# Differential attention: the probabilities are turned one step later, five units are in flight, and two row operations move to GpSimd

### Which function is being tuned?

```python
x = x + tanh(g_xattn[0]) * L0_xattn(layernorm(x), ctx_1024, ctx_1024, mask)
...
# L0_xattn
q1, q2 = (q[..., :DH], q[..., DH:])
k1, k2 = (k[..., :DH], k[..., DH:])
s1 = einsum('bhqd,bhkd->bhqk', q1, k1) * SCALE + attn_mask
s2 = einsum('bhqd,bhkd->bhqk', q2, k2) * SCALE + attn_mask
attn = softmax(s1) - lam * softmax(s2)
out = einsum('bhqk,bhkd->bhqd', attn, v)
rms = sqrt(mean(out * out, axis=-1, keepdims=True) + EPS)
out = out / rms * rms_scale
out = out * (1.0 - LAMBDA_INIT)
return out.transpose(0, 2, 1, 3).reshape(b, s, H * DH) @ W_o
```

### What does the change do?

- TensorE turns unit u-4 in step u instead of u-3; weighing, leaving, spreading and gathering follow one step later, and the projections' tasks are put in another order (the second Q at step 10, oT and out at 12 and 14, in the last batch at 11 and 13).
- Z, sums, maxima and coefficients hold five units instead of four, `second` three instead of two; the maxima wait for the turning of five units back.
- VectorE takes the reciprocals of the unit before after all four maxima instead of after two.
- The layer norm's rows (`xn`, batches 1 to 7) and the product of the heads' norm (`ON`) are made by GpSimd instead of VectorE; the first batch's rows stay on VectorE.
- The moments are taken at step 8 instead of 10, the layer norm's root at step 11 instead of 13, the context's split at step 12 instead of 10.

```diff
-    COPY, WEIGH, LEAVE, SPREAD, GATHER = 3, 7, 7, 8, 9
-    TAIL = 30
+    COPY, WEIGH, LEAVE, SPREAD, GATHER = 4, 8, 8, 9, 10
+    TAIL, DEPTH = 30, 5
...
-    second = sb("second", [P, 2, ST, S])
+    second = sb("second", [P, 3, ST, S])
...
-    small = sb("small", [P, 5 * S])
+    small = sb("small", [P, 3 * S])
...
-    Z = sb("Z", [P, 4, 2, ST, S])
+    Z = sb("Z", [P, DEPTH, 2, ST, S])
...
+        last = (11, 13) if b == B else (12, 14)
...
-            (8, "K", 2 * b + 3, b + 1), (10, "oT", b - 1, b - 1), (12, "out", b - 1, b - 1),
-            (14, "Q", 2 * b + 3, b + 1)) if 0 <= of < B and 16 * b + i >= 0]
+            (8, "K", 2 * b + 3, b + 1), (10, "Q", 2 * b + 3, b + 1), (last[0], "oT", b - 1, b - 1),
+            (last[1], "out", b - 1, b - 1)) if 0 <= of < B and 16 * b + i >= 0]
...
-        n, r = divmod(u - 13 - lag, HALF)
+        n, r = divmod(u - 14 - lag, HALF)
... (GpSimd)
+        def normalise(b):
+            pool.wait_ge(rstd_ready, b + 1)
+            pool.wait_ge(filled, FILLED["xT", b - 1])
+            for q in range(ST):
+                last = nc.gpsimd.tensor_scalar(xn[:, q, :], X[:, 2 * b + q, :], mv[:, q, 0:1], rstd[:, q:q + 1],
+                                               ALU.subtract, ALU.mult)
+            last.then_inc(xn_ready, 1)
...
-                wait(pool, turned, v - 1)
+                wait(pool, turned, v - 2)
...
+            for n in norms(u, 4):
+                heads = slice(n % 2 * HALF, n % 2 * HALF + HALF)
+                pool.wait_ge(rms_ready, 2 * n + 2)
+                if n > 1:
+                    pool.wait_ge(filled, FILLED["oT", n // 2 - 1])
+                nc.gpsimd.tensor_tensor(ON[:, :, heads, :], O[:, :, heads, :],
+                                        rms[:, :, heads].unsqueeze(3).to_broadcast([P, ST, HALF, DH]), ALU.mult)\
+                    .then_inc(on_ready, 1)
-            if i == 10 and b + 2 < B:
+            if i == 11 and b + 2 < B:
+                root(b + 2)
+            if i == 12 and b + 2 < B:
                 split_ctx(b + 2)
             if i == 13 and b + 2 < B:
-                root(b + 2)
+                normalise(b + 2)
... (VectorE)
-                wait(dve, turned, u - 3)
+                wait(dve, turned, u - DEPTH + 1)
...
-                    if m == 0 and u:
-                        recip(u - 1)
+                if u:
+                    recip(u - 1)
...
-            if i == 0 and b + 1 < B:
-                normalise(b + 1)
-            if i == 10 and b + 2 < B:
+            if i == 8 and b + 2 < B:
                 moments(b + 2)
...
-            for n in norms(u, 4):
-                heads = slice(n % 2 * HALF, n % 2 * HALF + HALF)
-                dve.wait_ge(rms_ready, 2 * n + 2)
-                if n > 1:
-                    dve.wait_ge(filled, FILLED["oT", n // 2 - 1])
-                nc.vector.tensor_tensor(ON[:, :, heads, :], O[:, :, heads, :],
-                                        rms[:, :, heads].unsqueeze(3).to_broadcast([P, ST, HALF, DH]), ALU.mult)\
-                    .then_inc(on_ready, 1)
```

More of the change, by code:

```diff
@@ L53, in differential @@
     Wo, OT = sb("Wo", [P, 2, DC, D], F32R), sb("OT", [P, 2, DC, S], F32R)
-    second = sb("second", [P, 2, ST, S])
+    second = sb("second", [P, 3, ST, S])
     O, sq, ON = sb("O", [P, ST, H, DH]), sb("sq", [P, ST, H, DH]), sb("ON", [P, ST, H, DH])
     oT = sb("oT", [P, S])
-    small = sb("small", [P, 5 * S])
+    small = sb("small", [P, 3 * S])
     rec = small[:, 0:64].rearrange("p (h m q) -> p h m q", h=H, m=2)
     ms, rms = (small[:, 64 + 32 * n:96 + 32 * n].rearrange("p (q h) -> p q h", q=ST) for n in range(2))
-    negmax, sums = (small[:, 128 + 16 * n:144 + 16 * n].rearrange("p (a m q) -> p a m q", a=4, m=2) for n in range(2))
-    coef = small[:, 160:168].rearrange("p (a q) -> p a q", a=4)
+    negmax, sums = (small[:, 188 + 20 * n:208 + 20 * n].rearrange("p (a m q) -> p a m q", a=DEPTH, m=2) for n in range(2))
+    coef = small[:, 228:238].rearrange("p (a q) -> p a q", a=DEPTH)
     stats = small[:, 168:180].rearrange("p (q k) -> p q k", q=ST)
@@ L227, in gpsimd @@
         root(1)
+        normalise(1)
         for u in range(1, UNITS + TAIL):
@@ L232, in gpsimd @@
                 pool.wait_ge(rec_ready, v + 1)
-                nc.gpsimd.tensor_tensor(coef[:, v % 4, :], rec[:, v % H, 1, :], sums[:, v % 4, 0, :], ALU.mult)\
+                nc.gpsimd.tensor_tensor(coef[:, v % DEPTH, :], rec[:, v % H, 1, :], sums[:, v % DEPTH, 0, :], ALU.mult)\
                     .then_inc(coef_ready, 1)
@@ L238, in gpsimd @@
                 pool.wait_ge(coef_ready, v + 1)
-                wait(pool, turned, v - 1)
+                wait(pool, turned, v - 2)
                 for q in range(ST):
-                    last = nc.gpsimd.tensor_scalar(second[:, v % 2, q, :], Z[:, v % 4, 1, q, :],
-                                                   coef[:, v % 4, q:q + 1], mem["minus_lambda"][:, v % H:v % H + 1],
+                    last = nc.gpsimd.tensor_scalar(second[:, v % 3, q, :], Z[:, v % DEPTH, 1, q, :],
+                                                   coef[:, v % DEPTH, q:q + 1], mem["minus_lambda"][:, v % H:v % H + 1],
                                                    ALU.mult, ALU.mult)
@@ L327, in turn @@
                     out = psT[u % 2][:, k * S + q * P:k * S + (q + 1) * P]
-                    nc.tensor.matmul(out, Z[:, u % 4, 0, q, k * P:(k + 1) * P], ident[:], is_transpose=True,
+                    nc.tensor.matmul(out, Z[:, u % DEPTH, 0, q, k * P:(k + 1) * P], ident[:], is_transpose=True,
                                      start=True, stop=False)
-                    last = nc.tensor.matmul(out, second[:, u % 2, q, k * P:(k + 1) * P], ident[:],
+                    last = nc.tensor.matmul(out, second[:, u % 3, q, k * P:(k + 1) * P], ident[:],
                                             is_transpose=True, start=False, stop=True)
@@ L414, in scalar @@
                         act.wait_ge(shifted, 4 * u + 2 * m + q + 1)
-                        last = nc.scalar.activation(Z[:, u % 4, m, q, :], Z[:, u % 4, m, q, :], ACT.Exp,
-                                                    bias=negmax[:, u % 4, m, q:q + 1], scale=-1.0,
-                                                    accum_out=sums[:, u % 4, m, q:q + 1])
+                        last = nc.scalar.activation(Z[:, u % DEPTH, m, q, :], Z[:, u % DEPTH, m, q, :], ACT.Exp,
+                                                    bias=negmax[:, u % DEPTH, m, q:q + 1], scale=-1.0,
+                                                    accum_out=sums[:, u % DEPTH, m, q:q + 1])
                 last.then_inc(exp_ready, 1)
@@ L443, in moments, with normalise_first @@
             last.then_inc(stats_ready, 1)
[L445 to L448, removed]
+        def normalise_first():
+            dve.wait_ge(rstd_ready, 1)
             for q in range(ST):
-                last = nc.vector.tensor_scalar(xn[:, q, :], X[:, 2 * b + q, :], mv[:, q, 0:1], rstd[:, q:q + 1],
+                last = nc.vector.tensor_scalar(xn[:, q, :], X[:, q, :], mv[:, q, 0:1], rstd[:, q:q + 1],
                                                ALU.subtract, ALU.mult)
@@ L479, in recip @@
             dve.wait_ge(exp_ready, u + 1)
-            nc.vector.reciprocal(rec[:, u % H], sums[:, u % 4]).then_inc(rec_ready, 1)
+            nc.vector.reciprocal(rec[:, u % H], sums[:, u % DEPTH]).then_inc(rec_ready, 1)
         moments(0)
         lower("k")
-        normalise(0)
+        normalise_first()
         lower("q")
@@ L501, in vector @@
                         nc.vector.tensor_tensor_reduce(
-                            Z[:, u % 4, m, q, :], psS[u % 2][m][:, q * S:(q + 1) * S], bias[:, u % MASKS, q, :],
-                            -1.0, FLT_MAX, ALU.add, ALU.min, negmax[:, u % 4, m, q:q + 1]).then_inc(shifted, 1)
-                    if m == 0 and u:
-                        recip(u - 1)
+                            Z[:, u % DEPTH, m, q, :], psS[u % 2][m][:, q * S:(q + 1) * S], bias[:, u % MASKS, q, :],
+                            -1.0, FLT_MAX, ALU.add, ALU.min, negmax[:, u % DEPTH, m, q:q + 1]).then_inc(shifted, 1)
+                if u:
+                    recip(u - 1)
             elif u == UNITS:
```

### Where does the old version spend its time?

How to read it: one execution, slowest core, us unless ns; L and a number is a source line. 1 busy time by engine, 2 the same in 40 slices (tenths; PEclk the granted TensorE clock), 3 DMA queues, 4 the chain that set the end, 5 groups by cost and what they waited for, 6 DMA issues and landing times.

```text
span 1020.5 us, 21437 instructions
## 1 busy us (share of the span) xinstructions
PE 902.8 (88%) x6695; PEld 711.5 (70%) x6695; DVE 742.6 (73%) x2630; ACT 648.3 (64%) x1877; POOL 478.6 (47%) x718
## 2 busy tenths in 40 slices
PE   3888999989998788889989999987989889889997
PEld 3667777767776567578856666774766666569987
DVE  4789999999999976465532322378887887876885
ACT  2778889899897752412213433236677777888874
POOL 2367777876776853237600020337142111037994
PEclk9699999999999899999989999989899999999999
DMA  8998987898789930612223232438654354114550
GB/s 189 222 199 171 195 208 172 195 192 196 176 180 175 281 115 1 220 65 104 78 77 96 93 124 70 101 67 172 128 101 65 56 146 68 33 38 140 186 187 31
DMA packets 106190, 135.53 MB, mean 133 GB/s; under 512 B 10272, under 2 KB 79840, under 8 KB 105952
## 3 DMA queue, kind: packets, MB, share of 16 engines
q1 hardware_dynamic: 96848, 119.88, 49.7%
q0 software_dynamic: 3072, 8.39, 2.8%
q10 hardware_dynamic: 6160, 5.90, 1.6%
HBM read 79.87 MB, written 16.52 MB: 94 GB/s over the span
## 4 chain that ended last, share of the span: by engine, by line
PE 39%; POOL 6%; DVE 6%; ACT 5%; issue 4%; DMA 1%; DVEq 0%; POOLq 0%; ACTq 0%
PE d_scores L901 7%; PE d_scores L805 6%; PE d_turned L817 4%; PE d_scores L1652 4%; PE d_summed L1589 4%; PE d_turned L917 3%; ACT p_Z L1845 3%; PE d_turned L1663 2%; POOL p_own L1543 2%; POOL p_wide L1543 2%; PE d_scores L1589 1%; DVE p_Z L2008 1%; PE d_scores L1640 1%; PE d_scores L909 1%; DVE x L1094 1%
## 5 line engine op out<-in xcount | busy, mean ns | idle before, releaser
L415 ACT ACTIVATE d_Z<-d_Z,d_small 128x256 f32<-128x256 f32 x512 | 253.5, 498 | 46.9 <-DVE d_small L501 46.2
L501 DVE CUSTOM_DVE_ANT_0 d_Z<-d_scores,d_bias 128x256 f32<-128x256 f32 x512 | 190.9, 409 | 6.1 <-PE d_scores L318 6.1
L241 POOL TENSOR_SCALAR d_second<-d_Z,d_small,minus_lambda 128x256 f32<-128x256 f32 x256 | 142.2, 565 | 32.8 <-PE d_turned L330 21.4
L328 PE MATMUL d_turned<-ident,d_Z 128*128 128x128 f32 x512 | 129.3, 292 | 0.0
L1845 ACT ACTIVATE p_Z<-p_Z,p_small 128x256 f32<-128x256 f32 x256 | 114.7, 500 | 21.6 <-DVE p_small L2008 21.1
L330 PE MATMUL d_turned<-ident,d_second 128*128 128x128 f32 x512 | 122.4, 278 | 0.0
L1652 PE MATMUL d_scores<-ident,p_Z 128*128 128x128 f32 x512 | 84.4, 288 | 28.6 <-ACT p_Z L1845 26.3
L318 PE MATMUL d_scores<-d_k_st,d_q_st 48*128 48x256 f32 x512 | 66.0, 338 | 43.0 <-DVE d_small L501 33.2
L805 PE MATMUL d_scores<-r_xT,r_Wup 128*128 128x512 f32 x384 | 94.3, 402 | 4.8 <-DVE r_xT L1067 4.8
L415 ACT ACTIVATION_READ_ACCUMULATOR d_Z<-d_Z,d_small 128x1 f32 x512 | 96.5, 189 | 0.0
L1652 PEld LDWEIGHTS d_scores<-ident,p_Z 128*128 128x128 f32 x512 | 54.8, 142 | 57.9 <-ACT p_Z L1845 37.3
(11 more groups left out here) (280 smaller groups left out, 2120.0 us busy)
## 6 DMA issues: line engine op xcount, KB each, us to landing
d_bias<-in_mask_full SPq DMA_DIRECT2D x64, 512.0 KB, 6.5
d_k_st<-d_k_src SPq DMA_DIRECT2D x96, 128.0 KB, 5.6
d_q_st<-d_q_src SPq DMA_DIRECT2D x96, 128.0 KB, 6.9
p_own_raw<-in_L_ffn_w SPq DMA_DIRECT2D x10, 1024.0 KB, 7.1
p_wide<-p_k_src SPq DMA_DIRECT2D x48, 128.0 KB, 4.5
p_wide<-p_q_src SPq DMA_DIRECT2D x48, 128.0 KB, 4.5
p_PT<-in_L_ffn_w SPq DMA_DIRECT2D x6, 1024.0 KB, 6.3
r_slots<-r_zeros SPq DMA_DIRECT2D x1, 4992.0 KB, 19.2
```

The source lines that it names most:

```text
L241: last = nc.gpsimd.tensor_scalar(second[:, v % 2, q, :], Z[:, v % 4, 1, q, :], coef[:, v % 4, q:q + 1], mem["minus_lambda"][:, v % H:v % H ...
L328: nc.tensor.matmul(out, Z[:, u % 4, 0, q, k * P:(k + 1) * P], ident[:], is_transpose=True, start=True, stop=False)
L415: last = nc.scalar.activation(Z[:, u % 4, m, q, :], Z[:, u % 4, m, q, :], ACT.Exp, bias=negmax[:, u % 4, m, q:q + 1], scale=-1.0, accum_ou ...
L501: nc.vector.tensor_tensor_reduce(Z[:, u % 4, m, q, :], psS[u % 2][m][:, q * S:(q + 1) * S], bias[:, u % MASKS, q, :], -1.0, FLT_MAX, ALU.a ...
```

### What were the times without the change?

| | |
|---|---|
| time, median of 3 runs (lowest, highest) | 1022.22 us (1020.03, 1022.37) |
| profiled execution: its own time, its span | 1022.43 us, 1020.5 us |
| mean granted TensorE clock, share of full speed | 0.967 |
| busy over the span: PE, DVE, ACT, POOL | 902.8, 742.6, 648.3, 478.6 us (88%, 73%, 64%, 47%) |
| four maxima instructions of a unit, L501 | x512, mean 409 ns |

### What happened to the run time?

The edit saved 0.64% of the run time.

The changed kernel takes 1013.0 us in the median of five runs (1011.66 to 1015.3) against 1022.22 us: by the medians it is faster by 9.2 us. The ratio that the single runs give is 0.9936, with a 95% interval from 0.9916 to 0.9957, a gain of some 4 to 9 us; so the direction is clear, and the 9.2 us of the medians lie at the upper edge. The profiled execution of it took 1012.98 us and its span is 1011.0 us, beside 1022.43 and 1020.5 us before.

A forecast was written before the change was run, and what follows sets the result against it. VectorE was taken to set the pace of the first attention, with TensorE next. 17 us from VectorE, minus 4 for returning waits and 1.5 for the drain, gave about 11 us, so 1010 us, range 1000 to 1020.

The forecast's parts named there:

- The direction and its reason: First attention: VectorE sets the pace, busy 34.1 of 35 us; faster by over 0.3% had chance 0.82.
- What VectorE could give: VectorE, first attention: about 10 us of row work and about 7 us of waits for GpSimd's roots, 17 us at most.
- 80%: VectorE: share counted of 6.7 us of products and 5.7 us of rows, since neighbouring durations overlap; about 10 us.
- A quarter of what TensorE leaves idle: Between TensorE and VectorE: 4 us return as new waits for scores and the turned tile; TensorE idle 27 to 30 us.
- the 14 rows at about 566 ns each: GpSimd: layer norm rows at about 566 ns, with 16 products at about 614 ns, 18 us in all.
- The way to the slower side: GpSimd, 80% busy, falls behind and holds up the turning, ending near 1027 us; slower by over 0.3% had chance 0.09.
- The extra step of distance: TensorE's turning one step later: covers one unit of GpSimd's bursts, which reach TensorE through `second`.
- The drain: End of the units: turning one step later lengthens it by about one shortened step, 1 to 2 us.

### Why the total was right, and which of its terms were not

The forecast was 1010 us in a range from 1000 to 1020; 1013.0 us was measured. The direction and its reason hold, but the closeness of the total is in part luck, as the points below show. VectorE set the pace of the first attention, and the gain comes from one of the two operations taken off it, the product of the heads' norm. With that block alone moved to GpSimd the kernel takes 1009.8 us, 11.4 us less than the kernel before. With the layer norm's rows moved too, in the same old order, it takes 1016.2 us. With the new order, the product on GpSimd and the rows on VectorE it takes 1009.6 us, no better than with the product's move alone. So the product's move makes the gain; the rows' move, as it was made, gives part of it back; and the deeper order alone adds nothing that these runs can show. Only with one more step, VectorE's reduction of the squares taken one step later, does the whole change go past the product's move, to 1005.2 us.

How the product's move makes it can be read from the traces, in the stretch of the units from the first maxima to the last. VectorE's work shrinks by 4.5 us and its 7.0 us of waiting for GpSimd's roots are gone, while its waits for the turned tiles grow from 4.5 to 9.0 us. The stretch is 6.9 us shorter than in the first trace of the kernel before and 9.3 us shorter than in the second. The move is not free on the other side: TensorE now stands 9.0 us waiting for the product, which GpSimd makes only after the roots. How much of the gain is the work and how much the wait was not separated by a run.

In the new order it matters far more where the product stands: with the rows on VectorE, 1009.6 us with the product on GpSimd and 1044.3 us with it on VectorE. VectorE's work differs by 4.6 us there and its idle time by 23.3 us: these are 14.7 us of waits for the roots and 8.9 us more of waits for turned tiles, in the main. While VectorE stands, no maxima are taken and TensorE finds no free bank for scores; the mean of its granted clock falls to 0.95 in six of seven windows of 35 us. In the kernel before that clock stayed at 1.00 between 75 and 320 us, so this part of the loss explains the slow variant and not the gain of the change.

Point by point:

- What VectorE could give was put at 17 us at most: 10 us of work and 7 us of waits for the roots. Measured, VectorE's work in the stretch of the units shrinks by 10.1 us and the 7.0 us of waits are gone. The size is right by luck: with both moves in the old order VectorE's work shrinks by only 6.8 us, 55% of the 12.4 us that the moved instructions last one by one, where 80% had been counted. The other 3.3 us come with the new order. The reciprocal that no longer splits the four maxima is a part of them (the maxima are busy 185.2 us instead of 191.1 in the two traces), but with the new order and both operations on VectorE its work is just 1.1 us less than before; where the rest comes from stays open.
- A quarter of what TensorE leaves idle, 4 us, was to return as waits between TensorE and VectorE, for the scores and for the turned tile. This step failed, in place and in size: of the 17.1 us, about 12 came back, for the stretch of the units is only 5.2 us shorter (7.6 against the second trace of the kernel before). The waits for the turned tiles did not grow (4.5 to 3.7 us). What grew was VectorE's wait for GpSimd's squares, from nothing to 11.4 us, in six of the sixteen reductions, once a batch, where GpSimd comes to the squares out of the split and the rows. Taking the reduction one step later removed that wait, made the stretch 7.9 us shorter and brought the kernel to 1005.2 us, so most of the 11.4 us was lost time.
- GpSimd was to take the 14 rows at about 566 ns each. This size was wrong: a row took 1224 ns, 17 us in all instead of 8, because it was priced by another instruction of the same shape. That is what makes the burst long. With the rows alone back on VectorE the wait for the squares falls from 11.4 to 0.4 us and the kernel takes 1009.6 us: as it was made, the rows' move earns nothing. Whether it would earn something with the reduction a step later (1005.2 us with the rows on GpSimd) was not set against the rows on VectorE with that same step.
- The way to the slower side, GpSimd falling behind, named the right engine and the wrong victim: it reached VectorE at the reduction, not TensorE at the turning. In the old order, with both moves, it does reach the turning: TensorE's turning waits 9.6 us for `second` (0.5 us with the product's move alone), VectorE waits 15.1 us for turned tiles, and the kernel takes 1016.2 us.
- The extra step of distance was to cover one unit of GpSimd's bursts. This held: the turning's wait of 9.6 us for `second` is gone in the changed kernel. It earned little, since VectorE waits at the squares instead.
- The drain, 1 to 2 us longer: from the last maxima to the last sum into x the traces show 39.7 us before and 40.2 after, so it grew by less than forecast.
- A term that the forecast did not have: of the 9.5 us between the two spans, 4.9 us lie before the start of the last sum into x (407.4 and 402.5 us) and 4.6 us behind it, where nothing was changed. In a second trace of the kernel before they are 7.4 and 2.8 us. Part of this difference is chance of one execution, since the two traces of the same kernel differ by 1.8 us there; in that part the windows show short stretches of lower TensorE clock in other places from trace to trace. How much of the 9.2 us belongs to it stays open. This is the luck in the total: the attention itself gave 5 to 7 us where 11 had been forecast, and the 3 to 5 us behind it, which no step of the forecast named, brought the sum close.

On the sizes of GpSimd's work there is a rule in the Trainium skill, page "GPSIMD Engine Reference", section "Engine selection": elementwise work with two inputs takes GpSimd about twice as long as VectorE, with one input roughly the line rate. The traces agree only in part: the product, with two inputs, takes 622 ns against 418, and `second`, with one, 556 ns; the row, with one input, takes 1224 ns against 406.

### What carries over to other kernels?

On an engine that sets the pace and works in order, an instruction that waits for a slower engine can cost its wait, and what the wait holds up, beside its own work (here 7.0 us of waits beside 4.5 us of work); moving it to the engine it waits for is worth a try, and the wait belongs in the count. Then see who waits for it on its new engine: here TensorE did, for 9.0 us. Before giving the helping engine more to do, look at what the busy engine takes from it next, in the step where the helper's burst ends: place that consumer a step later (1013.0 to 1005.2 us here), or keep the burst short. When a change has several parts, measure the smallest one alone; here one block was worth more than the whole as it was made.

### What did the runs show of the hardware that had not been expected?

Two GpSimd instructions with one 128x256 input, the same shape and two scalar operands each took 556 ns (multiply, multiply) and 1224 ns (subtract, multiply). The operations, their scalars and their source tiles differ, and which of these makes the difference was not tested; the instruction's own duration in a trace is the price to use.

TensorE's clock can fall within the first attention after a short stand. With both row operations on VectorE in the new order, TensorE stood for 2.26 us, and about 1.5 us after it resumed its granted clock went from 1.00 to 0.50 of 2.4 GHz for some 3 us. In the kernel before, the longest such wait between 75 and 320 us was 1.3 us, and the clock stayed at 1.00. But a long wait is not needed: with the product on GpSimd and the rows on VectorE in the new order, the clock also fell to 0.50, twice between 75 and 320 us, though no such wait was longer than 0.7 us there. So a long stand cannot be named as the cause of every fall, and that kernel still took only 1009.6 us. TensorE's waits for the maxima between 75 and 320 us in these three kernels (product and rows on VectorE in the new order, kernel before, rows alone on VectorE in the new order), and one window of the last:

```profile
PE d_scores L319 <- DVE d_small L502: 24.4, 21, 2.3
...
PE d_scores L318 <- DVE d_small L501: 19.8, 23, 1.3
...
PE d_scores L327 <- DVE d_small L510: 11.0, 22, 0.7
...
160.00:161.00 1.00, 1.00 (x6) 1.00 (x5) 1.00 (x6) 0.65 (x3) 0.90 (x4) 0.50 1.04 193
```

The Trainium skill, page "TensorE: Matmul & The Clock Gate", Part 1, says that a gate passes full or half of the clock's pulses by how busy the array has been; the two levels in these rows agree with it.
